# A conditioned gated feed-forward in exact-split fp32r: where the first mean's matmul and two sums run, and how the last output group is cut

**Trace summary.** One profiled execution on the slowest core, in us unless ns is written; L12 is line 12 of the kernel. 1 busy time (PEld: TensorE's weight loads), 2 busy tenths in 40 slices (PEclk: granted clock), 3 DMA queues, 4 the chain that ended last, 5 costly groups with the idle time before them and its releaser, 6 DMA issues.

```text
span 240.6 us, 2911 instructions
## 1 busy us (share of the span) xinstructions
PE 236.4 (98%) x1086; PEld 197.5 (82%) x1086; DVE 177.1 (74%) x214; ACT 135.9 (56%) x188; POOL 1.2 (0%) x5
## 2 busy tenths in 40 slices
PE   8999999999999999999999999999999999999994
PEld 8998788888887888888888888888888888888883
DVE  4997799997989689799999994887863452523053
ACT  5499978798999779985475541631513131322000
POOL 1000000000000000000000000000000000000000
PEclk9999999999999999999999999999999999999999
DMA  6999550587289946735622302110330750000044
GB/s 205 408 411 407 186 176 5 174 255 261 68 287 317 352 160 211 219 101 216 212 65 76 89 9 81 18 69 0 87 90 0 220 216 3 0 0 0 0 174 174
DMA packets 12365, 36.09 MB, mean 150 GB/s; under 512 B 1344, under 2 KB 2112, under 8 KB 12352
## 3 DMA queue, kind: packets, MB, share of 16 engines
q1 hardware_dynamic: 12208, 35.92, 43.6%
q10 hardware_dynamic: 144, 0.00, 0.0%
HBM read 33.82 MB, written 2.10 MB: 149 GB/s over the span
## 4 chain that ended last, share of the span: by engine, by line
PE 98%; DVE 0%; issue 0%
PE psum L465 15%; PE psum L467 15%; PE psum L469 14%; PE psum L561 11%; PE psum L559 11%; PE psum L560 11%; PE psum L354 3%; PE psum L360 3%; PE psum L425 2%; PE psum L426 2%; PE psum L403 2%; PE psum L402 2%; PE psum L388 2%; PE psum L387 2%; PE psum L447 2%; PE psum L446 2%
## 5 line engine op out<-in xcount | busy, mean ns | idle before, releaser
L559 PE MATMUL psum<-w_high,y_high 128*128 128x512 f32 x112 | 43.6, 389 | 0.0
L560 PE MATMUL psum<-w_low,y_high 128*128 128x512 f32 x112 | 43.6, 389 | 0.0
L561 PE MATMUL psum<-w_high,y_low 128*128 128x512 f32 x112 | 43.6, 389 | 0.0
L1047 DVE TENSOR_TENSOR y_low<-hidden,y_high 128x1024 fp32r<-128x1024 f32 x14 | 17.0, 1223 | 25.5 <-ACT y_high L755 25.3
L755 ACT CAST y_high<-hidden 128x1024 fp32r<-128x1024 f32 x14 | 14.7, 1054 | 35.0 <-PE psum L561 35.0
L465 PE MATMUL psum<-y_high,w_high 128*128 128x512 f32 x88 | 34.4, 391 | 0.0
L467 PE MATMUL psum<-y_low,w_high 128*128 128x512 f32 x88 | 34.3, 389 | 0.0
L469 PE MATMUL psum<-y_high,w_low 128*128 128x512 f32 x88 | 34.2, 389 | 0.0
L465 PE MATMUL psum<-y_high,plain_w_high 128*128 128x512 f32 x66 | 25.8, 391 | 0.0
L469 PE MATMUL psum<-y_high,plain_w_low 128*128 128x512 f32 x66 | 25.7, 389 | 0.0
L467 PE MATMUL psum<-y_low,plain_w_high 128*128 128x512 f32 x66 | 25.7, 389 | 0.0
(11 more groups left out here) (109 smaller groups left out, 407.9 us busy)
## 6 DMA issues: line engine op xcount, KB each, us to landing
ring<-in_m SPq DMA_DIRECT2D x34, 512.0 KB, 4.6
ring<-in_w SPq DMA_DIRECT2D x9, 512.0 KB, 3.8
hidden<-in_w SPq DMA_DIRECT2D x6, 512.0 KB, 12.6
scratch<-in_w SPq DMA_DIRECT2D x5, 512.0 KB, 3.9
hidden<-in_x SPq DMA_DIRECT2D x4, 512.0 KB, 5.3
scratch<-in_x SPq DMA_DIRECT2D x1, 2048.0 KB, 9.9
out<-scratch SPq DMA_DIRECT2D x8, 256.0 KB, 2.0
hidden<-in_cond_w SPq DMA_DIRECT2D x2, 128.0 KB, 2.2
```

The costliest lines, as they stand in the source:

```text
L559: nc.tensor.matmul(dst, h_high, w_high[:, w_set, m], start=start, stop=False)
L560: nc.tensor.matmul(dst, h_high, w_low[:, w_set, m], start=False, stop=False)
L561: return nc.tensor.matmul(dst, h_low, w_high[:, w_set, m], start=False, stop=stop)
L1047: nc.vector.tensor_tensor(h_part(y_low, u), hidden_of(u).rearrange("p (h t) -> p h t", h=2), h_part(y_high, u).bitcast(F32), ALU.subtract)\
```

**Starting point.**

| what | value |
|---|---|
| the profiled execution's own time | 242.6 us |
| its span | 240.6 us |
| PE busy | 236.4 us (98%) |
| DVE busy, ACT busy | 177.1 us (74%), 135.9 us (56%) |
| chain that ended last | PE 98%, DVE 0%, issue 0% |
| one 128x512 matmul | 389 ns, the next one starts 0.227 us after it (three in 0.68 us) |
| its weight load (PEld, overlaps PE) | 188 ns |
| granted TensorE clock | 0.9 or more in all 40 slices, mean 1.0 |
| PE waits of any length for another engine | one, 1.1 us, at the very start |
| first sum of y (`t_add(0)`, line 921) | starts 29.81, takes 1.22 us |

**Reference program.**

```python
W = weights[condition]                                  # per batch entry, 32 x 32, one of 16
y = jnp.einsum('bct,bcd->bdt', x, W)                     # x: 32 x 32 x 512, so 1024 tokens x 512
def binary_diff(w, base):
    d = w - base
    return base + jnp.mean(jnp.abs(d)) * jnp.sign(d)
W1, W2, W3 = binary_diff(w1, mean_w1), binary_diff(w2, mean_w2), binary_diff(w3, mean_w3)   # 1792 x 512 and turned
gate, up = y @ W1.T, y @ W3.T
out = x + (jax.nn.silu(gate) * up) @ W2.T
```

**Change tried.** Three places are changed. (1) In the second sign tile the matmul of the mean is issued after four of the tile's first eight matmuls, not ahead of them. (2) VectorE makes the first two sums of y between the chunks of w1 (after chunks 3 and 4 of 0 to 8), not after the last chunk and after the first staged difference; the second sum no longer waits for a sign. ScalarE takes the signs of pair 3 ahead of those of the first staged difference. (3) The last group's 512 columns are contracted as two halves of 256: twelve matmuls of 256 columns take the place of six of 512. The second half goes to the bank of group 0, where only the last two tiles' part is summed, and one more VectorE add of 256 columns joins it; the group is stored in two transfers of 128x256.

```diff
 # SyncE
-            for g in range(GROUPS):
+            for g in range(GROUPS - 1):
                 sp.wait_ge(result_ready, g + 1)
                 sp.dma_start(out_dram[:, g, :], result[:, g, :]).then_inc(out_done, 16)
-            sp.wait_ge(out_done, 16 * GROUPS)
+            for i, columns in enumerate(LAST_PARTS):        # the two halves of 512 columns
+                sp.wait_ge(result_ready, GROUPS + i)
+                sp.dma_start(out_dram[:, GROUPS - 1, columns], result[:, GROUPS - 1, columns]).then_inc(out_done, 16)
+            sp.wait_ge(out_done, 16 * (GROUPS + 1))
 # TensorE, early_sign
                     else:
-                        if half == 0:
-                            mean(gate, CHUNKS)
                         pe.wait_ge(early_base_read, half + 1)
                     dst = psum[:, SIGN_BANKS[u] + half, :]
                     for k in range(KT):
+                        if u == 1 and half == 0 and k == KT // 2:
+                            mean(gate, CHUNKS)
 # TensorE, contract (last tile before the last two, last group: stop is now set) and contract_last
-                for g in range(HG, GROUPS):
+                for g in range(HG, GROUPS - 1):
                     add_tile(a, g, False, False)
                     add_tile(b, g, False, True).then_inc(group_done, 1)
+                first, second = LAST_PARTS
+                add_tile(a, GROUPS - 1, False, False, first)
+                add_tile(b, GROUPS - 1, False, True, first).then_inc(group_done, 1)
+                pe.wait_ge(result_ready, 1)
+                add_tile(a, GROUPS - 1, True, False, second, OUT_BANKS[0])
+                add_tile(b, GROUPS - 1, False, True, second, OUT_BANKS[0]).then_inc(group_done, 1)
 # ScalarE
             plain_high(2)
+            w1_signs(3)
             signs(0)
             t_high(0, T1)
-            w1_signs(3)
 # VectorE
                 elif i == 1:
                     dve.wait_ge(t_added, 1)
-                    dve.wait_ge(w1_sign_done, 1)
...
                 if c == 0:
                     early_low(1)
-
-            t_add(0)
+                if c in (3, 4):
+                    t_add(c - 3)
...
             absorb(0)
-            t_add(1)
             early_gate(1)
...
+            columns = LAST_PARTS[1]
+            dve.wait_ge(group_done, GROUPS + 1)
+            dve.wait_ge(result_ready, GROUPS)
+            nc.vector.tensor_tensor(result[:, GROUPS - 1, columns], psum[:, OUT_BANKS[0], columns],
+                                    result[:, GROUPS - 1, columns], ALU.add).then_inc(result_ready, 1)
```

More of the change, by code:

```diff
@@ L132, in adaln_ffn @@
         LAST_C = [C_BANKS[(len(SEVEN) - 1 - i) % 2] for i in range(2)]
+        LAST_PARTS = [slice(0, HIDDEN // 2), slice(HIDDEN // 2, HIDDEN)]
         OUT_BANKS = [LAST[2], LAST[2] + 1, LAST_C[1], LAST[1], LAST[1] + 1, LAST_C[0], LAST[0], LAST[0] + 1]
@@ L551, in step, with add_tile @@
                 p3(q)
-            def add_tile(u, g, start, stop):
-                dst = psum[:, OUT_BANKS[g], :]
+            def add_tile(u, g, start, stop, columns=slice(0, HIDDEN), bank=None):
+                dst = psum[:, OUT_BANKS[g] if bank is None else bank, columns]
                 half, i = g // HG, g % HG
                 n = slice(i * P, (i + 1) * P)
-                w_set, m = u // 2 % 2, slice(u % 2 * UNIT, (u % 2 + 1) * UNIT)
+                w_set, m = u // 2 % 2, slice(u % 2 * UNIT + columns.start, u % 2 * UNIT + columns.stop)
                 h_high, h_low = h_part(y_high, u)[:, half, n], h_part(y_low, u)[:, half, n]
-                nc.tensor.matmul(dst, h_high, w_high[:, w_set, m], start=start, stop=False)
-                nc.tensor.matmul(dst, h_high, w_low[:, w_set, m], start=False, stop=False)
-                return nc.tensor.matmul(dst, h_low, w_high[:, w_set, m], start=False, stop=stop)
+                part = columns.stop - columns.start < HIDDEN
+                nc.tensor.matmul(dst, h_high, w_high[:, w_set, m], start=start, stop=False, skip_group_check=part)
+                nc.tensor.matmul(dst, h_high, w_low[:, w_set, m], start=False, stop=False, skip_group_check=part)
+                return nc.tensor.matmul(dst, h_low, w_high[:, w_set, m], start=False, stop=stop,
+                                        skip_group_check=part)
             def bank_free(g):
@@ L586, in contract @@
                 for g in range(GROUPS):
-                    last = add_tile(u, g, False, False)
+                    last = add_tile(u, g, False, u == TILES - 3 and g == GROUPS - 1)
                 last.then_inc(tile_summed, 1)
```

**After the run.** Change in run time: -0.35%.

| | before | after |
|---|---|---|
| median of 20 runs each | 243.06 us (242.53 to 244.0) | 242.18 us (241.92 to 243.38) |
| ratio of the times | | 0.9965, 95% interval 0.9955 to 0.9976 |
| the profiled execution's own time, span | 242.6, 240.6 us | 241.96, 240.2 us |

The ratio is a gain of 0.85 us (0.58 to 1.09) of 243.06. The page of the profile after, its first and fourth parts, shows the same kernel: TensorE is busy for 98% of the span and is 98% of the chain that ended last.

The account below looks back on a forecast made before the run. TensorE, busy 98% of the span, was taken to set the end, so only its list or the tail counts. Gains of 0.25 + 0.1 + 0.15, called less than half a microsecond of 243.43, gave 243.0 us, within 242.1 to 243.9.

Parts of the forecast that it names:

- Its three terms: Gains forecast for the mean's later matmul (0.25 us), the moved sums and signs (0.1), and the halved last group (0.15).
- The tail: Last group in halves: matmuls lose 0.1 us, last store issued 0.15 sooner, maybe landing 0.1 sooner; together 0.1 to 0.2.
- its rival: Last group: 188 ns weight loads hold 256-column matmuls, twelve take 2.26 us; 244.7 us with later partial sums; slower: chance 0.07.
- may land 0.1 us sooner: Last store: being half as long, it may land 0.1 us sooner than the 2.0 us of before.
- Its own two terms: Last store: issued some 0.15 us sooner, and landing perhaps 0.1 us sooner.
- The wait ahead of the mean: Second sign tile: the mean's matmul waits 0.26 us for the last partial sums; four matmuls later that goes, gaining 0.25.
- the row: Profile row of the mean's matmul before the change, read as waiting 0.26 us ahead of its weight load.
- The sums of y and the signs: Early part: sums delay differences, partial sums come 0.6 us later, coefficient 0.4 later; with pair 3's signs worth 0 to 0.3.
- the margin that the prediction counted on: First full weights: over a microsecond to spare before TensorE takes them at 33.97, so a later coefficient does no harm.

**Why the prediction was right, and where its sizes were off.**

**The main cause is the last group: its last add and last store handle half as many columns.** With the last group in two halves of columns alone, and everything ahead of it as before, the kernel took 242.29 us against 243.12, a ratio of 0.9968 (0.9956 to 0.9981). The whole change gave 0.9965 (0.9955 to 0.9976). The early part alone (the mean's matmul later, the two sums and the signs sooner) gave 0.9982 (0.9971 to 0.9993). In the traces the add behind the last matmul took 0.42 us, not 0.69, the last store was issued 0.12 us sooner after the group's first matmul, and it landed in 1.7 us, not 2.0. The two parts' estimates add up to 1.2 us where the whole gave 0.85; the intervals are wide enough for that.

**What holds the kernel.** The prediction said that TensorE sets the end and that its matmuls from the first full weights on stand back to back, so only its list or the tail behind it can be shortened. That held: the stretch from the first full weights to the last group's first matmul took 201.97 us in both traces. It forecast a gain of under half a microsecond, 243.0 us from 243.43, with 242.1 to 243.9 as the range. (Its three terms, 0.25, 0.1 and 0.15, make 0.5 us and so 242.9.) The measured 242.18 us lies near the lower end. Of the 0.8 us between 243.0 and 242.18 nearly half is the starting point: 243.43 was the median of three runs, and over twenty the kernel before took 243.06. The rest is the gain, 0.85 us (0.58 to 1.09), which is more than was forecast beyond the noise. So the direction and what holds the kernel were right, the size was not, and it is the width of the range that covers this.

**The tail, forecast at 0.1 to 0.2 us net.** The prediction took 0.12 us for a matmul of 256 columns, which is what they measured (236.02 to 236.14), so its rival, that the 188 ns weight loads hold them, did not happen. The Trainium skill, TensorE: Matmul & The Clock Gate, section Back-to-back issue gap, gives N/2.4 + 2.5 ns for an isolated matmul at the higher clock, an estimate of 109 ns for 256 columns; the trace's 120 ns is a little above. The prediction had the last store issued 0.15 us sooner, and the traces show 0.12. The step that failed is the length of that store: "may land 0.1 us sooner", where 128 KB took 1.7 us and 256 KB took 2.0. Its own two terms make 0.25 us, too, yet it put the tail at 0.1 to 0.2 and 0.15 in the sum. With the same halves but one store of 256 KB, landing went back to 2.0 us and the kernel's gain fell to 0.24 us (ratio 0.999, 0.9977 to 1.0003); that interval overlaps the one with two stores, so it is the landing time that shows this, and the run times only agree with it. The Trainium skill, DMA: Bandwidth & Descriptors, section Anatomy of one DMA — SWDGE (gpsimd) path, fits 2.0 us plus bytes/436e3 us for transfers issued by GpSimd, where these are issued by SyncE; an estimate from its slope is 0.30 us for 128 KB, and the traces agree with that difference, though its fixed 2.0 us is more than the 1.4 us they would leave.

**The wait ahead of the mean, forecast at 0.25 us.** This is the matmul of the partial sums of |w1 - mean_w1|, which now stands four matmuls later. The prediction read the 0.26 us that its weight load stood idle as time lost by TensorE, whose earlier matmuls were still running for part of it. In the pair of traces the move was worth 0.13 us: the sign tile with the mean in it took 4.00 us from the point where its first matmul could have started (29.97) to the first full weights, and 3.87 after the change. The rest of what was read as a wait is the mean's own cost: 3.87 us is still 0.24 more than sixteen matmuls at 0.227. Yet over many runs the early part gave 0.44 us (0.17 to 0.70; 0.24 by the medians), and the mean's move alone gave the same (242.85 us, ratio 0.9982, 0.9973 to 0.999). The prediction took one profiled execution for the usual one, which happened to have it short. There the last partial sum ended at 29.89. In four other profiled kernels in which VectorE does the same up to there as before, it ended at 30.07 to 30.42, and in one kernel with the sums between the chunks at 31.10. With the mean in its old place TensorE pays for all of that lateness: in five traces of such kernels the first full weights start 4.05 to 4.08 us after the last partial sum, wherever it falls. In the three of them that have the sums as before and a halved last group or halved adds, the stretch of 4.00 us is 4.12 to 4.21, so the later place is worth 0.25 to 0.34 us against them. In its new place the mean absorbed a last partial sum at 30.42 without a wait. So the forecast 0.25 us was about right, by luck: the row was misread, and that execution had little of the wait. The span of the profiled execution before, 240.6 us, stands against a median of 241.1 in later runs of the same kernel, and the one after the change, 240.2, against 240.4.

**The sums of y and the signs, forecast at 0 to 0.3 us.** The shape of the forecast is in the trace after: the first difference behind a sum starts at 24.52 (forecast 24.5), the next at 26.79 (26.9), and the partial sums come later but ahead of the mean's new place. They came 0.31 us later, not 0.6: the next difference started 0.49 us later, but the three of that group took 2.17 us in place of 2.35. The coefficient came 0.36 us later (forecast 0.4), and the first high part of the full weights was ready at 32.42 for its matmul at 33.94, so the margin that the prediction counted on held. Alone, with the mean in its old place, these moves gave 242.98 us, a ratio of 0.9997 (0.9987 to 1.0008). What they do is make room: the low part of a later pair of weights (pair 3) is ready 1.16 us ahead of its first matmul, not 0.40. With the mean moved alone and w1 late, that room was gone and TensorE lost 0.2 us there, 0.38 by the last group. Beside the mean's move, a gain of their own in the time was not shown.

**What stays open.** The trace accounts for some 0.4 us of the last group's 0.78 (0.46 to 1.07). Another 0.15 us or so is outside the span: the time is on average 1.92 to 1.94 us above the span before, and 1.78 to 1.81 in the kernels with the last group's matmuls in halves, but 1.83 to 1.89 in the others. No run here tells why. What is left, some 0.2 us, is no larger than the uncertainty of the measured gain. It is open, too, why the sums and signs alone were not slower: their trace has the first full weights at 34.54, 0.3 to 0.4 us later than in the three kernels named above.

**What to carry to other kernels.**

Where one engine is full from start to end, look at what hangs behind its last instruction: cut the last piece so that its large add runs under the last matmuls and the final transfer is small, and do both, since each alone gave a third or less of the 0.42 us that they gave together in the traces. A small reduction that waits for a load goes behind a few independent matmuls of the same engine; its price in one trace is not its price over many runs. Before taking a wait for a transfer from one profile, compare that execution's time with the median.

**What the runs showed of the hardware that was not expected.**

- A matmul of 256 columns started every 0.12 us while each weight load is recorded at 188 ns. The recorded loads overlapped one another (236.02 and 236.14, 0.19 us each) and did not hold the matmuls.
- The mean's matmul of 9 columns cost TensorE 0.24 us: its two weight loads take 0.41 us in the record, and the next matmul of 512 columns was followed only 0.31 us later (31.11 to 31.42), not 0.227.
- One staged transfer landed late enough in two of the eight profiled executions to stop VectorE for 0.54 and 0.60 us, and TensorE for 0.66 and 0.70 us a few microseconds later.
- The seven stores of 256 KB ahead of the last group's took 2.6 us to land at the median in the three kernels with halved matmuls, and 2.0 in the other five. In those three alone the trace has one transfer of the instruction queue (q8, 0.02 MB) among the stores, between 232 and 234. That it is the cause isn't shown, and these stores are off the path.
